# Joint stage of a two-layer mixed kernel: where GpSimd's products start, where the norms' addition stands, and how scaled rows reach the row buffer

## The edit

- GpSimd: `residual` waits, before its first product, for VectorE's semaphore `top` of the same step, which VectorE raises after the scan and the four maxima.
- VectorE: the wait for the square roots of the norms, the addition of 1e-6 (`n2`) and `pages_up` move from behind the copy of the logits (`scores`) and the first `result` to the front of the step; the reciprocals move one group ahead, `needed` moves between the two `normed`, and one drain goes.
- ScalarE: `scaled` multiplies `zA` in place, in the step in which the block's logits were scored, between the second `turned` and `norm`; it no longer stands between `gate_rows` and `norm_rows`. `norm_rows` moves ahead of `gate_rows`, and waits until the DMA below has read its buffer.
- SyncE: one more DMA a step (256 KB) carries `zA` to the first 128 columns of `rb`, behind the one that carries `X`; both count on `row_in`.
- GpSimd's `place` waits for both DMAs and no longer for `xs`.

```diff
--- before.py
+++ after.py
@@ -1287,7 +1287,7 @@
                     self.begin = not known or 0 <= i < HALF
                     self.cont = not known or 1 <= i <= HALF
                     self.end = not known or i >= 2
-                    self.ahead = {0: r, -1: r - 1 + m, -2: r - 1, 2: r + 1, 4: r + 2}
+                    self.ahead = {-2: r - 1, -1: r - 1 + m, 0: r, 1: r + m, 2: r + 1}
                     self.known = known
 
                 def placed_ahead(self, lag):
@@ -1318,6 +1318,9 @@
                                 sp.wait_ge(placed[m][g], 16 * TPU * k.ahead[0])
                         sp.dma_start(rb[m][:, :, :, R_X1:R_S1].rearrange("p g t c -> p (g t) c"),
                                      X[:, pair_tiles(k.i), :]).then_inc(row_in[m], 16)
+                        sp.wait_ge(s["xs"], k.i + 1)
+                        sp.dma_start(rb[m][:, :, :, 0:C].rearrange("p g t c -> p (g t) c"), zA[m])\
+                          .then_inc(row_in[m], 16)
 
                     def step(k):
                         i = k.i
@@ -1334,7 +1337,7 @@
                     steps(sp, step)
                     sp.wait_ge(we1_in, 16 * HALF)
                     for m in range(2):
-                        sp.wait_ge(row_in[m], 8 * HALF)
+                        sp.wait_ge(row_in[m], 16 * HALF)
                         for g in range(2):
                             sp.wait_ge(placed[m][g], 8 * TPU * HALF)
 
@@ -1366,6 +1369,8 @@
 
                     def residual(j, m):
                         pool.wait_ge(s["gsil"], j + 1)
+
+                        pool.wait_ge(s["top"], j - 1)
                         pool.tensor_tensor(gv[m], gv[m], X[:, pair_tiles(j), :], ALU.mult).then_inc(s["xm"], 1)
                         pool.wait_ge(s["xm"], j + 1)
                         pool.tensor_tensor(carrier[:, 0:1], carrier[:, 2:3], carrier[:, 3:4], ALU.add)
@@ -1382,8 +1387,7 @@
                     def place(k, g):
                         p, m, r = k.i - 2, k.m, k.ahead[-2]
                         pool.wait_ge(s["idx"], p + 1)
-                        pool.wait_ge(row_in[m], 16 * (r + 1))
-                        pool.wait_ge(s["xs"], p + 1)
+                        pool.wait_ge(row_in[m], 32 * (r + 1))
                         pool.wait_ge(s["sh"], 2 * p + g + 1)
                         pool.wait_ge(s["s1"], 2 + 2 * p + g + 1)
                         pool.tensor_tensor(carrier[:, g:g + 1], carrier[:, 2:3], carrier[:, 3:4], ALU.add)
@@ -1620,7 +1624,10 @@
                         act.wait_ge(ld[m], 32 * (k.ahead[lag] + 1))
                         act.activation(gv[m], gv[m], ACT.Silu).then_inc(s["gsil"], 1)
 
-                    def norm_rows(j, m):
+                    def norm_rows(k):
+                        j, m = k.i + 1, 1 - k.m
+                        if k.placed_ahead(1):
+                            act.wait_ge(row_in[m], 32 * k.ahead[1])
                         act.wait_ge(s["rstdA"], j + 1)
                         for t in range(PT):
                             last = act.activation(zA[m][:, t, :], x1_flat[:, bass.ds(C * (PT * j + t), C)], ACT.Identity,
@@ -1634,13 +1641,10 @@
                     def weight():
                         act.activation(sc, th, ACT.Identity, bias=PHALF[:, 0:1], scale=0.5)
 
-                    def scaled(k):
-                        m = 1 - k.m
-                        for g in range(2):
-                            row_room(k, -1, m, g)
+                    def scaled(i, m):
+                        act.drain()
                         for t in range(PT):
-                            last = act.activation(rb[m][:, t // TPU, t % TPU, 0:C], zA[m][:, t, :], ACT.Identity,
-                                                  scale=sc[:, t:t + 1])
+                            last = act.activation(zA[m][:, t, :], zA[m][:, t, :], ACT.Identity, scale=sc[:, t:t + 1])
                         last.then_inc(s["xs"], 1)
 
                     def step(k):
@@ -1653,13 +1657,10 @@
                             affine(p - 1, 1, 7)
                         if k.cont:
                             gate(p, 1)
+                        if k.turn:
+                            norm_rows(k)
                         if k.rows:
                             gate_rows(k, 2)
-                        if k.cont:
-                            scaled(k)
-                        act.drain()
-                        if k.turn:
-                            norm_rows(i + 1, 1 - m)
                         if k.cont:
                             queries(k, 0, 7)
                         if k.turn:
@@ -1673,6 +1674,8 @@
                             queries(k, 1, 7)
                         if k.turn:
                             turned(i + 1, 1 - m, 1, 7)
+                        if k.begin:
+                            scaled(i, m)
                         if k.cont:
                             norm(p, 0)
                         if k.begin:
@@ -1855,27 +1858,28 @@
                     def step(k):
                         i, m, p = k.i, k.m, k.i - 1
                         q = 1 - m
+                        if k.cont:
+                            dve.wait_ge(s["nrm"], p + 1)
+                            dve.tensor_scalar(n2[:, :, :], n2[:, :, :], 1e-6, None, ALU.add)
+                            pages_up(q)
                         if k.begin:
                             scores(k)
                         if k.end:
                             result(k, 0, 7)
-                        if k.cont:
-                            pages_up(q)
                         dve.drain()
                         if k.cont:
-                            dve.wait_ge(s["nrm"], p + 1)
-                            dve.tensor_scalar(n2[:, :, :], n2[:, :, :], 1e-6, None, ALU.add)
+                            inverse(0)
+                            inverse(1)
                             pages_of(q)
                         if k.end:
                             slots(k)
                         dve.drain()
                         if k.cont:
-                            inverse(0)
-                            inverse(1)
+                            normed(0)
                             needed(q)
-                            dve.drain()
-                            normed(0)
                             normed(1)
+                        dve.drain()
+                        if k.cont:
                             given(q)
                         if k.begin:
                             best(i, m)
```

## The computation

```python
# layer 1, s: linear attention, 16 heads of 8 channels
q  = silu(x + x @ Wq.T + bq) + 0.5
ks = silu(x + x @ Wk.T + bk) + 0.5          # two of them
q  = q  / (norm(q,  axis=-1) + 1e-06)       # the norms' addition
ks = ks / (norm(ks, axis=-1) + 1e-06)
state = prod_k(einsum(ks, vs)); out = layernorm(q @ state) @ Wo.T + bo
# layer 1, f: experts
logits = x @ gate_w
topk_ids, topk_val = argmax(logits), max(logits)
xs = x * sigmoid(topk_val)[:, None]         # the scaled rows
order = argsort(topk_ids)
d = ragged_dot(silu(xs[order] @ Wg) * (xs[order] @ Wu), Wd)
routed_out = d[argsort(order)]
```

## The kernel as it stood

| what | value |
| --- | --- |
| median of 3 runs | 1350.48 us (1349.44 to 1352.45) |
| profiled execution | 1349.88 us, span 1348.1 us |
| mean granted TensorE clock | 0.953 |
| busy over the span: PE / DVE / ACT / POOL | 87% / 73% / 61% / 48% |
| stretch 1000 to 1060 us (inside the joint stage): PE / DVE / ACT / POOL busy | 53.38 / 50.68 / 46.30 / 36.41 of 60 us |

### Profiler output for the unedited kernel

How to read it: one execution, slowest core, us unless ns; L and a number is a source line. 1 busy time by engine, 2 the same in 40 slices (tenths; PEclk the granted TensorE clock), 3 DMA queues, 4 the chain that set the end, 5 groups by cost and what they waited for, 6 DMA issues and landing times. The chain is left out here.

```text
span 1348.1 us, 28591 instructions
## 1 busy us (share of the span) xinstructions
PE 1172.4 (87%) x8326; PEld 941.2 (70%) x8326; DVE 980.0 (73%) x3556; ACT 817.5 (61%) x1993; POOL 647.0 (48%) x1096
## 2 busy tenths in 40 slices
PE   5999999999991799999999984888888988589993
PEld 3777778787761577777777763666767767489993
DVE  3777777777777777777777763788888888557773
ACT  2575666756650466666665652677777777457772
POOL 3443434434321345555454543366566564427776
PEclk9999999999996899999999996999999999889997
DMA  4424243342421122222222212343443433257662
GB/s 167 145 91 153 93 140 109 99 146 87 147 73 33 37 50 55 45 60 40 65 40 62 54 18 67 94 151 107 140 146 107 141 120 111 89 156 231 223 221 72
DMA packets 140732, 141.02 MB, mean 105 GB/s; under 512 B 18662, under 2 KB 119885, under 8 KB 140672
## 3 DMA queue, kind: packets, MB, share of 16 engines
q1 hardware_dynamic: 125248, 111.38, 26.1%
q0 software_dynamic: 14848, 26.77, 7.2%
q10 hardware_dynamic: 576, 2.15, 0.4%
HBM read 67.63 MB, written 62.13 MB: 96 GB/s over the span
## 5 line engine op out<-in xcount | busy, mean ns | idle before, releaser
L377 ACT ACTIVATE pr<-ps,nmx 128x256 f32<-128x256 f32 x256 | 117.9, 473 | 44.2 <-DVE nmx L424 43.5
L365 ACT ACTIVATE big<-ps,BHS 128x256 f32<-128x256 f32 x256 | 107.2, 470 | 61.3 <-PE ps L242 60.6
L242 PE MATMUL ps<-big,W 128*128 128x256 f32 x512 | 130.9, 400 | 5.6 <-ACT big L370 5.5
L255 PE MATMUL ps<-W,big 128*128 128x128 f32 x1024 | 131.0, 282 | 0.0
L255 PEld LDWEIGHTS ps<-W,big 128*128 128x128 f32 x1024 | 119.9, 192 | 13.9 <-ACT big L365 9.9
L2188 POOL DMA_INDIRECT out<-X,io x96 | 102.6, 1068 | 28.9 <-issue 28.9
L242 PEld LDWEIGHTS ps<-big,W 128*128 128x128 f32 x512 | 95.7, 197 | 26.8 <-ACT big L370 15.6
L424 DVE TENSOR_REDUCE nmx<-ps 128x2 f32<-128x512 f32 x128 | 82.5, 686 | 38.4 <-PE ps L277 38.1
L1003 POOL DMA_INDIRECT ffn<-big,si x64 | 93.7, 1464 | 26.6 <-issue 26.6
L432 DVE COPY pT<-ps 128x512 f32<-128x512 f32 x128 | 82.5, 686 | 9.5 <-PE ps L286 9.3
L510 POOL TENSOR_TENSOR big<-big,EPS 128x2 f32<-128x2 f32 x32 | 6.7, 210 | 155.8 <-DVE big L459 155.8
(11 more groups left out here) (287 smaller groups left out, 3378.8 us busy)
## 6 DMA issues: line engine op xcount, KB each, us to landing
srt<-big SPq DMA_DIRECT2D x16, 1584.0 KB, 5.8
X<-srt SPq DMA_DIRECT2D x24, 800.0 KB
big<-we SPq DMA_DIRECT2D x16, 768.0 KB, 7.5
big<-we SPq DMA_DIRECT2D x16, 384.0 KB, 3.5
X<-srt SPq DMA_DIRECT2D x24, 256.0 KB, 3.0
big<-x SPq DMA_DIRECT2D x32, 128.0 KB, 2.2
X<-big SPq DMA_DIRECT2D x32, 128.0 KB, 2.1
xw<-big SPq DMA_DIRECT2D x32, 128.0 KB, 1.9
```

The lines of the kernel that those rows point to most:

```text
L242: last = pe.matmul(pb[2 * g + f // 2][:, f % 2 * S:(f % 2 + 1) * S], W0[:, l, 512 + f * P:512 + (f + 1) * P], zT2[:, g, :], start=True, st ...
L255: last = pe.matmul(pb[4 + g][:, t * C:(t + 1) * C], hT[:, g, f, t * P:(t + 1) * P], W0[:, l, 1024 + f * C:1024 + (f + 1) * C], start=(f == ...
L365: act.activation(hT[:, g, f, :], pb[2 * g + half][:, f % 2 * S:(f % 2 + 1) * S], ACT.Silu, bias=BHS[:, l, f:f + 1], scale=GELU).then_inc(s ...
L377: last = act.activation(pr[:, g, h, t, :], pb[2 * g + h][:, t * S:(t + 1) * S], ACT.Exp, bias=nmx[:, g, h * TPU + t:h * TPU + t + 1], accu ...
```

## Measured

Run time went up by 1.4%.

The changed kernel took 1369.28 us, median of 8 runs (1365.4 to 1375.32), beside 1351.09 us for the kernel before: ratio 1.0143, 95% interval 1.0121 to 1.0165. It is slower by 18 us, outside the predicted range. The profiled execution took 1363.32 us with a span of 1361.5 us and a mean granted clock of 0.952; it is the quickest of its kernel. The others show clocks of 0.939 to 0.949, and the time goes with them: 1365.4 us at 0.949, 1368.98 us at 0.945, 1375.32 us at 0.939. The kernel before ran beside the experiments at 0.948 to 0.959.

What follows compares the result with a forecast made beforehand. No engine is full in the joint stage: VectorE's chain bounds a step's front half, TensorE and ScalarE the back half. Gains of 9.5 + 3 - 2 = 10.5 us give 1340 us, range 1331 to 1352.

Steps and rivals of the forecast that it cites:

- scans no longer stretched: VectorE's scan in the joint stage: about 1.0 us saved in 9 or 10 of 16 steps, 9.5 us in all.
- a shorter front of the step: Front of VectorE's step: norms' addition moved into its wait for TensorE's logits, one drain less; 0.2 us a step, 3 us.
- less 2 us: GpSimd's later product delays scatters, inverse deviations and ScalarE's roots, for which VectorE waits before copying logits: 0.1 us a step back.
- holding the product until the maxima are out removes it: GpSimd's product beside VectorE's scan: waiting for the maxima was to end the scan's stretch of about 1.2 us.
- The price: Stretched scan's cost on the path: 20.95 us to the next scan from a long one, 19.77 us from a short one.
- the slip: GpSimd's product starts later, behind normalised rows and gate; scatters and inverse deviations slip by up to a microsecond.
- the forecast's own way to a slower time: GpSimd's slip and the added DMA delay roots and logits 1 us or more in all 16 steps: about 1355 us; slower 0.13.

## Afterwards

### Why the prediction was wrong

Forecast was 1340 us, by a sum of 9.5 us from scans no longer stretched, 3 us from a shorter front of the step, less 2 us. Measured was 1369.3 us, 18 us slower than the kernel before.

**The main cause.** GpSimd's 128x512 product moved from VectorE's scan (the running count over experts) onto another operation of the same chain, and TensorE's clock fell in the longer gap that this chain leaves it. In the changed kernel the product starts 2.2 us behind the scan in eight of 16 steps and stretches `fresh`, a 128x32 addition, from 0.19 to 1.47 us; GpSimd's second wide operation stretches the small conversion behind it to 0.56 us. Scan, `fresh` and conversion together take 28.5 us in the changed kernel and 23.7 us before. TensorE waits 32.6 us in 14 times before the attention matmuls, where it was 10.8 us in 12 times, and behind that wait its granted clock falls to 0.50, which lengthens five of 15 steps by one to three us in the profiled run. With GpSimd's two wide operations cut to two columns, the changed kernel took 1333.9 us and its clock stayed at 1.00 in 14 of 15 steps: the two cost it 35 us. In the kernel before they cost 14 us (1338.2 us without them). The difference of 22 us holds the whole loss of 18 us, and the other parts of the change gain 4 us. In the profiled runs 6.3 us of that difference are longer stretch and 8.4 us the clock; in the medians, where the clock was lower than in the changed kernel's profiled run, the clock's share is about 15 of the 22 us, an estimate by subtraction.

**The scan.** That the product stretches the scan, on the path, was right: with it held back the scan took 0.28 us in all 16 steps. The step that failed is "holding the product until the maxima are out removes it": the stretch goes wherever the product and the addition behind it go. Holding the product back alone in the kernel before gave 4.3 us and not 9.5, because `fresh` then takes 0.37 to 0.48 us, once 0.77 us (0.19 before), and the conversion 0.57 us in all 13 steps that have the product. The trace of the kernel before shows it already. In its step with the scan at 999.94 the product starts behind the scan by itself, and the conversion there takes 0.57 us where it takes 0.24 us behind a long scan:

```profile
1000.90 1.28 POOL L1369 TENSOR_TENSOR big<-big,X 128x512 f32<-128x512 f32 x1
...
1003.14 0.57 DVE L1785 CAST W<-mx_i 128x4 f32<-128x4 uint32 x1
```

The price was too high as well: it came from 20.95 less 19.77 us, and in the step of 20.95 us the clock had fallen to 0.92. The steps behind a scan of 1.47 us with the clock at 1.00 took 20.45 to 20.68 us, 0.7 to 0.9 us more than 19.77.

**When the product starts.** The forecast took the wait for the maxima as what sets its start. It ended last once in the changed kernel. What set it was that `slots`, the copy that makes the indices of GpSimd's scatters, had gone behind the reciprocals (1.36 us), so that indices and scatters came later, and that ScalarE's gate, which the product needs, had gone behind the normalisations (1.64 us). The forecast saw the gate's move and priced the slip at part of 0.1 us a step, and did not see the move of `slots` at all. With `slots` alone put back the kernel took 1353.5 us, 16 us less; with the gate put back too, 1350.8 us.

**The shorter front.** The sign was right: without GpSimd's wide operations the changed kernel's 15 steps took 286.9 us and those of the kernel before 289.5 us, 2.6 us less, where 3 less 2 was forecast. Of these 2.6 us, 1.5 us are the scan, `fresh` and the conversion (11.9 us in the one, 10.4 us in the other), so about 1 us is left for the front itself. The wait for the roots in front of the logits ended last in each of 14 steps, but took 0.34 us where VectorE had waited 0.8 us for TensorE. The added DMA of 256 KB landed in 2.8 us and no wait for it shows. So the forecast's own way to a slower time, roots and logits held back by 1 us or more in each step, is not what happened.

**The clock.** The forecast had no term for it. With 14 filler matmuls in TensorE's gap and nothing else changed, the clock stayed at 1.00 in the joint stage and the kernel took 1359.4 us, 10 us less, though VectorE was held up just as long and the filler added 8.2 us to the steps in which the clock had not fallen. The spread of the changed kernel's runs goes with the clock: 1363.3 us at a mean clock of 0.952, 1375.3 us at 0.939. The Trainium skill, "TensorE: Matmul & The Clock Gate", section "What's actually happening", says that the clock is set by how busy the engine has lately been; the traces agree, with a fall from 1.00 to 0.50 after 4 us in which it was busy 1.38 us.

**What holds the two engines.** The Trainium skill, "SBUF — State Buffer", section "SBUF: two separate sides", says that VectorE and GpSimd contend for one pair of SBUF ports, as an exclusive lock for a whole instruction, where a VectorE operation has two SBUF inputs or runs in a two-port mode. The traces agree: the scan, `fresh` (two SBUF tiles) and the conversion end 0.03 to 0.1 us behind GpSimd's operation, while the 0.42 us and 0.68 us operations that read the matmul banks keep their durations beside the product. The conversion has a single input, and no run shows which of the two cases it is.

**What stays open.** With `slots` and gate put back, the clock still fell in five steps, behind TensorE gaps of 1.6 to 1.7 us (2.4 us in the first); in the kernel before with the wait for the maxima the same stretch of VectorE (19.1 us in both) left three gaps of 0.7 to 0.8 us (before the queries' transposes, before those of the normalised rows, and before attention), and the clock held. TensorE's waits in these places add up to nearly the same, 33.5 and 32.9 us. So the change costs by its other parts too, once VectorE's chain is stretched: without the wide operations those parts gained 4 us, and with them and both orders put back they lose 4 us against the kernel before with the wait for the maxima alone. That it is the rows' earlier arrival which merges short gaps into one long one, and so lets the clock fall, is read from the traces and was not tried by itself.

### What to carry to other kernels

A collision of two engines is not removed by moving one of them: list what the other engine runs in the place where it will land, and look in the trace of the kernel before for a step in which it already lands there. Then find what really sets the start of the moved operation; a new semaphore says only when it may not start, and here an index copy of 0.16 us, put behind 1.36 us of reciprocals, decided it and cost 16 us. Where TensorE waits on the stretched chain, add a term for the clock, and look at how its idle time is divided and not only at the sum: here the falls cost 9 us in the profiled run, and the added stretch 6 us.

### What the runs showed of the hardware

- The hold works in the other direction too. GpSimd's scatter, 1.0 us alone, took 1.82 us when it was issued 0.1 us behind the start of a 0.95 us VectorE operation on two SBUF tiles, and a 128x1 addition of GpSimd took 0.75 us. In four steps the small addition came 0.01 to 0.02 us ahead of VectorE's operation and took 0.19 us, the first scatter took 1.20 to 1.23 us, and `fresh` behind it about 0.7 and not 1.47 us.
- Which engine's row starts first does not tell which is held. The scan of 1.47 us starts 0.10 us ahead of GpSimd's product, and `fresh` of 1.46 us 0.12 us ahead of it (1003.63 and 1003.75 us), and both end behind it.
- TensorE's clock fell behind single gaps of 1.6 to 2.7 us, in some steps and not in others with the same gap: of the eight steps in a row with `fresh` at 1.47 us, the first four ran at 1.00 (20.8 us) and the other four at 0.92 to 0.86 (22.2 to 23.7 us).
